# Three x slots and later guard norms in a fused layer norm, attention and gated mixture kernel

## What was changed

The x tiles get three slots in place of two, so a tile's load waits for the turn of three tiles before. The third lies where the weights law3 of the router lay; these now lie over the first two slots and are loaded after the last turn, where before they were loaded beside tile 8. Buffers of the sparsemax move to make room. The small matmul of the norm bound and the maximum behind it come 12 and 13 steps after the fill, not 8 and 9, for the eight K and Q fills of the first 64 steps; the quarter sums stay where they are.

```diff
-def at_step(fills, later):
+def at_step(fills, later, first=0):
     out = {}
     for i, f in enumerate(fills):
-        out.setdefault(DONE[f] + later, []).append(i)
+        out.setdefault(DONE[f] + later + (first if DONE[f] < PRO else 0), []).append(i)
     return out
...
-ROPE_PT, ROPE_NM, ROPE_MX = at_step(ROPES, 6), at_step(ROPES, 8), at_step(ROPES, 9)
+ROPE_PT, ROPE_NM, ROPE_MX = at_step(ROPES, 6), at_step(ROPES, 8, 4), at_step(ROPES, 9, 4)
...
-        xs = [b16(32768, 4096), b16(40960, 4096)]
+        xs = [b16(32768, 4096), b16(40960, 4096), b16(51712, 4096)]
...
-        law3 = b16(51712, 4352).rearrange("p (fc c) -> p fc c", c=136)
+        law3 = b16(32768, 4352).rearrange("p (fc c) -> p fc c", c=136)
...
-        htok = b16(36864, 2048)
+        htok = b16(59904, 2048)
...
-                e.dma_start(out=xs[t % 2], in_=xb[128 * t:128 * t + 128, :]).then_inc(s_x[t % 2], 16)
+                e.dma_start(out=xs[t % 3], in_=xb[128 * t:128 * t + 128, :]).then_inc(s_x[t % 3], 16)
...
             wv_load(1)
-            for t in range(2, NT):
-                e.wait_ge(s_tr, 4 * (t - 1))
+            x_load(2)
+            wv_load(2)
+            for t in range(3, NT):
+                e.wait_ge(s_tr, 4 * (t - 2))
                 x_load(t)
-                if t < 4:
-                    wv_load(t)
-                if t == 8:
-                    e.dma_start(out=law3.rearrange("p fc c -> p (fc c)"), in_=law).then_inc(s_law, 16)
+                if t == 3:
+                    wv_load(3)
+
+            e.wait_ge(s_tr, 4 * NT)
+            e.dma_start(out=law3.rearrange("p fc c -> p (fc c)"), in_=law).then_inc(s_law, 16)
...
-                x = xs[t % 2]
-                e.wait_ge(s_x[t % 2], 16 * (t // 2 + 1))
+                x = xs[t % 3]
+                e.wait_ge(s_x[t % 3], 16 * (t // 3 + 1))
```

More of the change, by code:

```diff
@@ L183, in build_nc @@
         sdv, rsd, nmr = f32(60616, 1), f32(60620, 1), f32(60624, 1)
-        htok = b16(36864, 2048)
-        zl, rv, mf = f32(40960, 128), f32(41472, 128), f32(41984, 128)
-        tau, sr, cnt, rc = f32(42496, 16), f32(42560, 16), f32(42624, 16), f32(42688, 16)
+        htok = b16(59904, 2048)
+        zl, rv, mf = f32(41984, 128), f32(42496, 128), f32(43008, 128)
+        tau, sr, cnt, rc = f32(43520, 16), f32(43584, 16), f32(43648, 16), f32(43712, 16)
         z3, rv3, mf3 = (a.rearrange("p (t c) -> p t c", c=8) for a in (zl, rv, mf))
@@ L192, in build_nc @@
         s_cst, s_id, s_m32, s_law, s_cs = sem("s_cst"), sem("s_id"), sem("s_m32"), sem("s_law"), sem("s_cs")
-        s_x = [sem("s_x0"), sem("s_x1")]
+        s_x = [sem("s_x0"), sem("s_x1"), sem("s_x2")]
         s_wv = [sem(f"s_wv{i}") for i in range(4)]
@@ L540, in turn @@
                         fc = 8 * i + j
-                        mm = e.transpose(pt[:, 128 * j:128 * j + 128], xs[t % 2][:, 128 * fc:128 * fc + 128], c_id[:])
+                        mm = e.transpose(pt[:, 128 * j:128 * j + 128], xs[t % 3][:, 128 * fc:128 * fc + 128], c_id[:])
                     mm.then_inc(s_tr, 1)
```

## What the kernel has to compute

```python
xn = layernorm(x)                                   # x: 4 x 2048 x 4096
q, k, v = xn @ wq + bq, xn @ wk + bk, xn @ wv + bv  # 32 heads of 128; 8 for k and v
q, k = rope(q), rope(k)
s = softmax(q @ k.T / sqrt(128)) @ v                # no mask
base = xn @ W_base.T + b_base
w = sparsemax(xn @ W_router.T + b_router)           # 8 experts
ffn = base + sum over experts e of w[e] * (xn @ lora_A[e]) @ lora_B[e]
return x + s * silu(ffn)
```

## The kernel as it stood

| what | value |
|---|---|
| time before, median of 3 | 1741.01 us (1734.77 to 1758.53) |
| the profiled execution's own time | 1751.65 us |
| span of its slowest core (core 2) | 1750.1 us |
| TensorE busy | 1674.5 us (96%) |
| VectorE busy | 687.2 us (39%) |
| ScalarE busy | 894.9 us (51%) |
| spans of the 8 cores | 1727.3 to 1750.1 us |
| mean granted clock of the 8 cores | 0.974 to 0.993 |

### Its profile

How to read it: one execution, slowest core, us unless ns; L and a number is a source line. 1 busy time by engine, 2 the same in 40 slices (tenths; PEclk the granted TensorE clock), 3 DMA queues, 4 the chain that set the end, 5 groups by cost and what they waited for, 6 DMA issues and landing times.

```text
span 1750.1 us, 46962 instructions; the slowest of 8 cores (1727.3 to 1750.1 us)
## 1 busy us (share of the span) xinstructions
PE 1674.5 (96%) x17770; PEld 1199.4 (69%) x18048; DVE 687.2 (39%) x1836; ACT 894.9 (51%) x1333; POOL 87.2 (5%) x193
## 2 busy tenths in 40 slices
PE   2799998999999999999999999999999999999998
PEld 2645583768568686767586868585676767777777
DVE  3667327333352424242543333333524242424242
ACT  2233202454455656554556565644556565656566
POOL 1000000000000000000000000000000000000000
PEclk8878889999999999999999999999999999999999
DMA  9675141122232222221222222223222222222200
GB/s 145 115 124 106 30 88 26 39 50 47 48 65 52 50 53 52 56 52 39 50 53 50 52 51 52 50 52 62 53 51 52 51 53 51 52 50 52 51 32 32
DMA packets 30313, 100.04 MB, mean 57 GB/s; under 512 B 3984, under 2 KB 6032, under 8 KB 22800
## 3 DMA queue, kind: packets, MB, share of 16 engines
q0 software_dynamic: 8784, 62.13, 20.9%
q1 hardware_dynamic: 21312, 34.89, 6.2%
HBM read 142.36 MB, written 16.78 MB: 91 GB/s over the span
## 4 chain that ended last, share of the span: by engine, by line
PE 92%; DVE 2%; DMA 2%; issue 2%; ACT 1%; DVEq 1%; ACTq 0%; POOLq 0%
PE pb L612 30%; PE pb L608 28%; PE pb L624 13%; PE pb L640 10%; PE pb L550 7%; DMA ar<-xb 2%; PE pb L586 2%; PE pb L541 2%; DVE ar L299 1%; ACT ar L498 0%; DVE ar L307 0%; DVE part L411 0%; DVE ar L408 0%; ACT xnt L486 0%; DVEq L409 0%
## 5 line engine op out<-in xcount | busy, mean ns | idle before, releaser
L498 ACT ACTIVATE ar<-pb,cneg 128x512 bf16<-128x512 f32 x1024 | 701.9, 687 | 603.7 <-PE pb L640 536.2
L612 PE MATMUL pb<-xnt,ar 128*128 128x512 bf16 x2522 | 633.1, 379 | 4.5
L608 PE MATMUL pb<-ar,xnt 128*128 128x128 bf16 x8192 | 551.0, 219 | 9.0 <-issue 0.2
L608 PEld LDWEIGHTS pb<-ar,xnt 128*128 128x128 bf16 x8192 | 505.7, 98 | 56.8
L612 PEld LDWEIGHTS pb<-xnt,ar 128*128 128x128 bf16 x2560 | 249.5, 98 | 245.2 <-issue 2.3
L624 PE MATMUL pb<-vt,ar 128*128 128x129 bf16 x4096 | 379.0, 220 | 2.1 <-ACT ar L498 1.6
L624 PEld LDWEIGHTS pb<-vt,ar 128*128 128x128 bf16 x4096 | 283.9, 98 | 105.5 <-issue 2.5
L640 PE MATMUL pb<-ar 128*128 128x512 bf16 x784 | 297.1, 379 | 0.0
L550 PE MATMUL pb<-ar,xnt 128*128 128x512 bf16 (+1 forms) x800 | 132.8, 333 | 5.4 <-ACT xnt L486 5.4
L408 DVE STREAM_TRANSPOSE ar<-ar 128x512 bf16<-128x512 bf16 x80 | 56.9, 711 | 159.9 <-ACT ar L520 159.5
L550 PEld LDWEIGHTS pb<-ar,xnt 128*128 128x128 bf16 x800 | 67.4, 105 | 64.9 <-issue 58.5
(11 more groups left out here) (68 smaller groups left out, 749.5 us busy)
## 6 DMA issues: line engine op xcount, KB each, us to landing
ar<-wblk POOLq DMA_DIRECT2D x36, 1056.0 KB, 9.3
ar<-xb POOLq DMA_DIRECT2D x16, 1024.0 KB, 9.9
ar<-xr SPq DMA_DIRECT2D x64, 256.0 KB, 2.6
out<-ar SPq DMA_DIRECT2D x64, 256.0 KB, 2.8
ar<-wvp POOLq DMA_DIRECT2D x4, 1024.0 KB, 21.5
ar<-law POOLq DMA_DIRECT2D x1, 1088.0 KB, 15.6
ar<-bbr SPq DMA_DIRECT2D x16, 64.0 KB, 7.7
ar<-cosf POOLq DMA_DIRECT2D x1, 512.0 KB, 14.6
```

The source lines that it names most:

```text
L498: e.activation(exps[n % 4], bank[n % 3][:], AF.Exp, bias=cneg[:, u % 8:u % 8 + 1], scale=RSC).then_inc(s_exp, 1)
L608: mm = e.matmul(ps[:, 128 * (j // 33):128 * (j // 33) + 128], tile_of(t)[:, fc, :] if fc < 32 else hwT[:, 128 * t:128 * t + 128], wt[:, 12 ...
L612: mm = e.matmul(ps[:], wt[:, 128 * j:128 * j + 128], xn4[:, b, j, :], start=j == 0, stop=j == 31)
```

## Measured

The kernel now needs 1.4% less time.

The changed kernel takes 1716.32 us (median of 4 runs), 0.9862 of the kernel before, with a 95% interval of 0.9823 to 0.9901; disturbed runs, one of each kernel here, are left out of that ratio and of every time below. The rest lay at 1715.26 to 1717.28 us after, median 1715.4, and at 1734.77 to 1758.53 us before. The prediction was 1731 us, a gain of 10.

A forecast was written before the change was run, and what follows sets the result against it. Until 250 us it saw no single engine as the bound throughout, TensorE waiting on DMA and VectorE for x tiles. About 6 us (x tiles), nothing (router's weights) and 4 us (norms) made 10 us: 1731 us, range 1716 to 1744.

The forecast's parts named there:

- what the clock might do: Whole kernel, worst core counts: near 1718 us if closed gaps keep the clock full, 1745 if denser work lowers it longer.
- about 6 us for the x tiles: Turns of x tiles before the router: a third slot sends loads one turn sooner, closing TensorE's gaps, about 6 us.
- 1.8 of the gap before turn 5: TensorE idles 4.93 us before turn 5 for VectorE, which at about 8.7 us per tile still paces it; 1.8 gained.
- nearly all of that before turn 6: TensorE idles 4.29 us before turn 6 because tile 6's load goes out late; a third slot removes nearly all.
- a load that moves for free: Router's weights, now loaded after turn 15: two value steps of some 8.4 us each cover a 10 to 15 us landing; no cost.
- 4 us for the norms: Behind the router: four waits for quarter sums, 6.4 us, shrink with later norm steps; VectorE and LoRA transposes limit this to 4.
- the case that closed gaps keep the clock full: Whole kernel: if the closed gaps kept the granted clock full, the time would be near 1718 us; no separate chance given.
- nothing behind would lose the gain: Attention steps after the first scores: they keep TensorE busy, so the whole 10 us gain reaches the end.

## Looking back

### Why the prediction was right in its direction and less than half of the size

The time fell from about 1739 to 1715.4 us. A turn is TensorE's transpose of one x tile; turn 5 is that of tile 5. **The main cause is that with three slots the load of an x tile goes out one turn sooner in every tile.** With that single thing undone (three slots and all addresses kept, each load held until the turn two tiles before) the kernel took 1725.6 us, 10.2 us more; over the last six tiles turns then followed each other at 9.2 to 9.9 us on average, and in the changed kernel at 8.74. That is TensorE's own pace, one turn and one value step: from 100 to 150 us it is busy for 50.00 of 50.00 us on all eight cores, and VectorE waits for it.

From one kernel to the other it goes in three steps. The later norms alone took the kernel from 1739.1 to 1733.0 us; with the router's weights out of the stream of tiles as well, and each load still held as two slots hold it, it took 1725.6 us; with the third slot used, 1715.4. With the weights put back into the stream and three slots it took 1717.12 us. So the slot is worth 10.2 us with the weights out of the stream and 15.9 (1733.0 - 1717.12) with them in it, and the weights 7.4 us with two slots and 1.7 with three. These times come from three series of runs, in which the kernel before had medians of 1739.1, 1739.7 and 1741.0 us, so that a difference between series is good to a microsecond or two.

The measured time lies at the lower edge of the stated range, 1716 to 1744 us. That range was drawn for what the clock might do; that it reaches down to a time which the x tiles brought about is luck.

- *The prediction counted about 6 us for the x tiles: 1.8 of the gap before turn 5 and nearly all of that before turn 6.* This is the step that failed. Without the norm edit, slots and late weights took the kernel from 1739.1 to 1722.55 us: 16.6 us. The gap before turn 6 did close. That before turn 5 stayed at 4.93 us on all eight cores: VectorE was said to pace it, but it ends with ScalarE, which copies turned tile 4 (3.76 us) before it takes tile 5's square root, so no slot can shorten it. And the prediction stopped at turn 6, since on core 2, the slowest core of the profiled execution, the later turns stood 10.50 us apart with TensorE 100% busy. That core was granted 0.81 there, and slow matmuls hid the loop behind them. On cores at full clock two slots make a loop, read here from the run with two slots and late weights: from the start of a turn to the next load into its slot 2.5 us, from there to the start of the statistics 8.3, and from these to that tile's turn 7.9. That is 18.7 us for two tiles, where TensorE needs twice 8.74. Of the cores of the same execution that kept the clock, core 0 waited 5.64 us before turn 9 and under 1 us before several others, and each long wait was followed by a turn of 3.57 instead of 1.95 us. The Trainium skill, "Perfetto Trace Analysis", section "Optimization Strategy", says that the same gap repeated over a stretch can mean that there is not enough SBUF for the next tile; the traces agree, with waits of 0.3 to 1.6 us in every tile or every second one from turn 10 on with two slots, on the four cores that kept the clock, and none with three.
- *It took the router's weights as a load that moves for free.* That they cost nothing at their new place was right: in the changed kernel they leave 13.1 us before the router, which starts with no wait. That they cost something at the old one was missed. With two slots, moving that load alone, beside tile 15, gave 1734.1 instead of 1739.1 us. With three slots a load of the same size put back beside tile 8 gave 1717.12 us, 1.7 us above the changed kernel, with waits of 0 to 1.42 us in its trace. The two shares depend on each other: most of what the weights cost was lack of a slot.
- *It counted 4 us for the norms, since VectorE has no spare time there and the LoRA transposes wait for it.* The mechanism was right and the size off: the edit alone gave 1733.0 us, 6.1 us, and the stretch from the first fill to the first scores fell from 64.4 to 58.0 us. What VectorE still holds up is 0.80 us at one small matmul and 0.56 us at the transposes. So VectorE had more to spare than the prediction allowed it.
- *It gave 1718 us as the case that closed gaps keep the clock full.* The time came out near, for another reason. The kernel with the norms alone has two slots and all their gaps, and its profiled execution showed no stretch at 0.81; in the runs of the kernel before that it was compared with every core's mean clock was 0.987 or more, and they took 1737 to 1743 us. So the low clock of four cores in the profiled execution before (0.974 to 0.978 over the whole) was that execution's, and the 24 us are not its removal.
- *That nothing behind would lose the gain* held: the first scores begin at 275 to 281 us on the eight cores instead of 294 to 317, and the end comes earlier by about as much.

### What to carry to other kernels

Before the price of a buffer is read from a trace, look for a core, or a stretch, in which the consumer runs at full clock: a slow consumer hides a loop of load, preparation and release that is only a little too long. Work that loop out as a sum of rows (here some 9.4 us per tile against 8.74), and multiply the difference by the tiles: over the nine turns behind turn 6 that gives some 6 us, an estimate, of the 10.2 measured. The one big gap at the start is only the visible part. And ask of each gap what ends it: the one before turn 5 ends with ScalarE's copies of the tile before, and was not the slots' to close. One more slot also makes an odd extra load in the stream nearly free.
